# 32 of the 392 gathers of a graph kernel done ahead of its edge stage, into other SBUF slots

## The edit

Half of it concerns the gathers. The IN gathers of tiles 3, 9, 15, ... 189 (32 of 392) are left out of the edge stage. They are done before it, into the 32 row slots of `xs` and `hs`, which now are one tensor. Those into `hs` wait for the last transpose of stage one (`hT_ready`), those into `xs` for `spare_used`, and all are put among the last clears. The loop over tiles now has 12 tiles in its body where it had 4, so that the slot of each tile is known by its place.

Four changes come along. The bias is loaded by SP's queue, first of all, and not by GpSimd's. The VectorE step `split_out` (the low part of the OUT product) comes at the end of its own tile ahead of `split_g`, and not at the start of the next, and ScalarE's order of the two is swapped likewise. The batch-norm scale and shift of the first two groups of stage three are done by VectorE and not by GpSimd. SP loads the first groups of stage three later: four of them behind the first scatter, the four into `xs` behind tile 93.

```diff
 # GpSimd
-            clears(8, 28)
+            clears(8, 21)
+            def gather_ahead(n):
+                nc.gpsimd.indirect_dma_start(
+                    out=ahead_rows[:, n, :], out_offset=None, in_=x,
+                    in_offset=bass.IndirectOffsetOnAxis(ap=gather_cols[:, AHEAD_TILES[n], IN:IN + 1], axis=0)).then_inc(
+                        ahead_in[n // AHEAD_HALF], 16)
+            pool.wait_ge(hT_ready, GROUPS)
+            for n in range(AHEAD_HALF, AHEAD_ROWS):
+                gather_ahead(n)
+                if n % 4 == 3:
+                    clears(17 + n // 4, 18 + n // 4)
+            pool.wait_ge(spare_used, 1)
+            for n in range(AHEAD_HALF):
+                gather_ahead(n)
+                if n % 4 == 3:
+                    clears(25 + n // 4, 26 + n // 4)
             for t in range(SLOTS, GATHERS_AHEAD):
                 for d in range(2):
                     gather(t, d)
-                clears(24 + t, 25 + t)
-            clears(31, CLEARS // CLEARS_AHEAD)
+                clears(25 + t, 26 + t)
...
             def gather(t, d):
+                if d == IN and t in AHEAD_TILES:
+                    return
...
-            scale_rows(Group(0, 0))
-            shift_rows(Group(0, 0))
-            scale_rows(Group(0, 1))
 # SP
+            sp.dma_start(blank[:, 0:H2], b_x2i...to_broadcast([P, H2])).then_inc(bias_in, 16)
...
+            sp.wait_ge(scattered[IN], 16)
-            for group in range(len(x3)):
+            for group in range(SLOTS, len(x3)):
+                load3("x", Group(0, group))
+            sp.wait_ge(g_ready, AHEAD_TILES[AHEAD_HALF - 1] + 1)
+            for group in range(SLOTS):
                 load3("x", Group(0, group))
 # VectorE
             def tile(t, place, b):
-                if is_tile(t - 1):
-                    split_out(t - 1, (b - 1) % SLOTS)
...
+                if is_tile(t):
+                    split_out(t, b)
                 if is_tile(t + 2):
                     split_g(t + 2, (b + 2) % SLOTS)
...
+            for group in range(FIRST_GROUPS):
+                dve.wait_ge(h3_ready, group * 2 + 2)
+                h = h3[group][:, :, :]
+                v.tensor_tensor(h, h, A_rows[:], ALU.mult).then_inc(first_scaled, 1)
+                dve.wait_ge(first_scaled, group + 1)
+                v.tensor_tensor(h, h, C_rows[:], ALU.add).then_inc(first_ready, 1)
```

More of the change, by code:

```diff
@@ L148, in build @@
         C_rows = sb("C_rows", [P, ROWS, D])
-        xs = sb("xs", [P, SLOTS, ROWS, D])
-        hs = sb("hs", [P, SLOTS, ROWS, D])
+        node_rows = sb("node_rows", [P, 2 * SLOTS, ROWS, D])
+        xs, hs = node_rows[:, 0:SLOTS], node_rows[:, SLOTS:2 * SLOTS]
+        ahead_rows = node_rows[:].rearrange("p b r f -> p (b r) f")
+        AHEAD_ROWS = 2 * SLOTS * ROWS
+        AHEAD_HALF = AHEAD_ROWS // 2
+        PERIOD = 12
+        AHEAD_AT = (3, 9)
+        AHEAD_TILES = [PERIOD * (n // 2) + AHEAD_AT[n % 2] for n in range(AHEAD_ROWS)]
+        assert PERIOD % SLOTS == 0 and AHEAD_TILES[-1] < TILES
         spare = [xs[:, k // 2].rearrange("p r f -> p (r f)")[:, (k % 2) * H2:(k % 2 + 1) * H2] for k in range(2 * SLOTS)]
@@ L261, in build @@
         gathered = [sem(f"gathered_{b}") for b in range(SLOTS)]
+        ahead_in = [sem(f"ahead_in_{half}") for half in ("xs", "hs")]
         cols_ready, idxT_ready = sems("cols_ready idxT_ready")
@@ L277, in build @@
             "h3_ready h3T_ready h3T_hi h3T_lo own_ready gates_in gates_ready")
+        first_scaled, first_ready = sems("first_scaled first_ready")
         bn_scaled, bn_h_ready, diff_ready, gated_ready, mixed, summed = sems(
@@ L298, in tiles_ahead, with later_place, in_ahead, in_rows @@
             for t in range(-AHEAD, 0):
-                step(t, -1, t % SLOTS)
+                step(t, divmod(t, PERIOD), t % SLOTS)
         def over_tiles(engine, step):
[L303 to L309, removed]
+            for t in range(PERIOD):
+                step(t, (0, t), t % SLOTS)
+            with engine.Fori(1, TILES // PERIOD - 1) as i:
+                for k in range(PERIOD):
+                    step(i * PERIOD + k, (i, k), k % SLOTS)
+            for t in range((TILES // PERIOD - 1) * PERIOD, TILES):
+                step(t, divmod(t, PERIOD), t % SLOTS)
+        def later_place(place, n):
+            turn, k = place
+            return turn + (k + n) // PERIOD, (k + n) % PERIOD
+        def in_ahead(place):
+            turn, k = place
+            return k in AHEAD_AT and not (isinstance(turn, int) and turn * PERIOD + k not in AHEAD_TILES)
+        def in_rows(place, b):
+            if not in_ahead(place):
+                return xg[IN][b]
+            turn, k = place
+            return ahead_rows[:, bass.ds(turn * len(AHEAD_AT) + AHEAD_AT.index(k), 1), :].rearrange("p a f -> p (a f)")
+        def gathers_done(place, b):
+            turn, k = place
+            if isinstance(turn, int):
+                return sum(1 if t in AHEAD_TILES else 2 for t in range(b, turn * PERIOD + k + 1, SLOTS))
+            per_turn = sum(1 if t in AHEAD_AT else 2 for t in range(b, PERIOD, SLOTS))
+            return turn * per_turn + sum(1 if t in AHEAD_AT else 2 for t in range(b, k + 1, SLOTS))
         def is_tile(t):
@@ L375, in shifted, with in_first @@
                 return Pair(self.unit, self.pos + k)
+        FIRST_GROUPS = 2
         FIRST = Pair(0, 0)
         LAST = Pair(UNITS, 2 * (GROUPS - UNITS * UNIT) - 1)
+        def in_first(group):
+            return isinstance(group, int) and group < FIRST_GROUPS
         def is_first(step):
@@ L392, in load1 @@
                 sp.dma_start(x1_double[k % SLOTS], x_doubles[k]).then_inc(x_in[k % SLOTS], 16)
+            sp.dma_start(blank[:, 0:H2], b_x2i.rearrange("(q n) -> q n", q=1).to_broadcast([P, H2])).then_inc(bias_in, 16)
             for k in range(SLOTS // 2):
@@ L440, in _ @@
         def _(pool):
-            pool.dma_start(blank[:, 0:H2], b_x2i.rearrange("(q n) -> q n", q=1).to_broadcast([P, H2])).then_inc(bias_in, 16)
             nc.gpsimd.memset(ident[:], 0.0)
@@ L507, in _ @@
                     gather(t, d)
-                clears(24 + t, 25 + t)
-            clears(31, CLEARS // CLEARS_AHEAD)
+                clears(25 + t, 26 + t)
+            assert GATHERS_AHEAD + 25 == CLEARS // CLEARS_AHEAD
             for k, (r, n) in enumerate(REST_CLEARS):
@@ L527, in shift_rows @@
             def shift_rows(g3):
-                pool.wait_ge(bn_scaled, g3.index + 1)
+                pool.wait_ge(bn_scaled, g3.index + 1 - FIRST_GROUPS)
                 h = rows3(g3, h3, g3.h_slot)
@@ L537, in nodes3 @@
             def nodes3(g3):
-                if g3.shifted(1).there:
+                if g3.shifted(1).there and not in_first(g3.index + 1):
                     shift_rows(g3.shifted(1))
@@ L635, in deviation, with relu @@
                 nc.scalar.activation(e_std[:, b, :], e_mv[:, b, :, 1], ACT.Sqrt, bias=eps_col[:]).then_inc(estd_ready, 1)
-            def relu(t, b, d):
+            def relu(t, place, b, d):
                 if d == IN:
@@ L640, in relu @@
                     before(act, gT_ready, t, SLOTS)
-                ins = nc.scalar.activation(g[:, b, d, :], xg[d][b], ACT.Relu, bias=e_b[:, b, d:d + 1], scale=e_r[:, b, d:d + 1])
+                rows = xg[OUT][b] if d == OUT else in_rows(place, b)
+                ins = nc.scalar.activation(g[:, b, d, :], rows, ACT.Relu, bias=e_b[:, b, d:d + 1], scale=e_r[:, b, d:d + 1])
                 if d == OUT:
@@ L653, in split_g, with tile @@
                 nc.scalar.copy(gT_hi[:, b], gT_ps[b % 2]).then_inc(gT_hi_ready, 1)
-            def tile(t, turn, b):
+            def tile(t, place, b):
                 if is_tile(t + 3):
-                    relu(t + 3, (b + 3) % SLOTS, IN)
+                    relu(t + 3, later_place(place, 3), (b + 3) % SLOTS, IN)
                 if is_tile(t - 1):
@@ L660, in tile @@
                 if is_tile(t + 3):
-                    relu(t + 3, (b + 3) % SLOTS, OUT)
+                    relu(t + 3, later_place(place, 3), (b + 3) % SLOTS, OUT)
                 if is_tile(t + 2):
@@ L668, in tile @@
                     deviation(t + 4, b)
+                if is_tile(t):
+                    split_out(t, b)
                 if is_tile(t + 2):
                     split_g(t + 2, (b + 2) % SLOTS)
-                if is_tile(t):
-                    split_out(t, b)
             save_constants()
@@ L675, in _ @@
             over_tiles(act, tile)
-            tile(TILES, TILES // SLOTS, 0)
+            tile(TILES, divmod(TILES, PERIOD), 0)
             def relu3(p):
@@ L868, in split_s, with spread_of @@
                                        s_ps, ALU.mult, ALU.add).then_inc(s4_ready, 1)
-            def spread_of(t, turn, b):
-                dve.wait_ge(gathered[b], turn * 32 + 32)
+            def spread_of(t, place, b):
+                dve.wait_ge(gathered[b], gathers_done(place, b) * 16)
+                for half in range(2):
```

(21 more changed lines are left out.)

## The computation

```python
h = relu(layernorm(x))                           # over each row
f = (h - mean) * rsqrt(var + EPS) * gamma + beta # batch norm over the 50000 nodes
feat_in, feat_out = f @ W_in + b_in, f @ W_out + b_out
a_in  = segment_sum(feat_in[src]  * iw[:, None], dst, N)
a_out = segment_sum(feat_out[dst] * ow[:, None], src, N)
xi = concatenate((a_in, a_out), 1) @ W_x2i + b_x2i
hh = f @ W_h2h
gate = sigmoid(xi[:, :D] + hh[:, :D]); new = tanh(xi[:, D:] + hh[:, D:])
out = x + new + gate * (f - new)
```

## The kernel as it stood

| | before |
|---|---|
| median of 3 runs | 2362.58 us (2361.41 to 2366.45) |
| profiled execution, its own time | 2361.37 us |
| its span in the profile | 2359.7 us |
| busy: PE, DVE, ACT, POOL | 90%, 91%, 65%, 75% |
| DMA, 0 to 340 us | 98 to 101% busy, about 410 GB/s |
| DMA, 500 to 1500 us (edge stage) | 80% busy, 124 GB/s |
| POOL in that stretch | 403.28 and 403.32 us of each 500 us |
| DVE in that stretch | 455.74 and 455.82 us of each 500 us |

### Its profile

The page is one execution under the profiler, slowest core; times in us unless marked ns, Lnnn a source line. Parts: engine busy times, 40 slices in busy tenths (PEclk is TensorE's granted clock), DMA queues, the critical chain, the costliest instruction groups (busy, mean ns, idle before and its releaser), DMA issues.

```text
span 2359.7 us, 39665 instructions
## 1 busy us (share of the span) xinstructions
PE 2114.7 (90%) x9840; PEld 1595.4 (68%) x9840; DVE 2144.2 (91%) x7502; ACT 1544.9 (65%) x3065; POOL 1766.6 (75%) x1208
## 2 busy tenths in 40 slices
PE   3666655999999999999999999996999998999997
PEld 2455533777777777777777777774777776777775
DVE  6999984999999999999999999994999999999998
ACT  4777753666666666666666666665777666777664
POOL 3211123888888888888888888886999999999998
PEclk8655567999999999999999999998999999999999
DMA  9999998778877777777788887887799888999885
GB/s 384 422 424 416 413 392 337 123 124 124 124 124 124 125 123 125 124 124 125 123 125 122 125 123 124 124 123 130 246 297 305 290 292 280 296 302 294 296 291 183
DMA packets 141111, 517.19 MB, mean 219 GB/s; under 512 B 20248, under 2 KB 20764, under 8 KB 109904
## 3 DMA queue, kind: packets, MB, share of 16 engines
q0 software_dynamic: 90176, 257.89, 52.7%
q1 hardware_dynamic: 50832, 258.12, 31.7%
HBM read 258.94 MB, written 256.98 MB: 219 GB/s over the span
## 4 chain that ended last, share of the span: by engine, by line
DMA 48%; POOL 31%; issue 12%; DVE 6%; PE 1%; POOLq 1%; ACT 0%; DVEq 0%; ACTq 0%
DMA pre_gates<-pres,rows_u 33%; DMA pre_gates<-pres 15%; POOL pres L481 9%; POOL hs L525 4%; POOL pre_gates L495 4%; POOL g L535 3%; POOL hs L530 3%; POOL M L525 2%; POOL merge L535 2%; POOL M L530 2%; POOL more_results L535 2%; DVE gT_lo L973 1%; DVE g L999 1%; DVE g L994 1%; DVE psum L982 1%
## 5 line engine op out<-in xcount | busy, mean ns | idle before, releaser
L495 POOL DMA_INDIRECT pre_gates<-pres,rows_u x392 | 616.9, 1574 | 145.5 <-issue 120.1
L481 POOL DMA_INDIRECT pres<-in_x,gather_cols x392 | 387.6, 989 | 119.7 <-DMA pre_gates<-pres,rows_u 95.0
L1105 PE MATMUL psum<-Wh_hi,gT_hi 128*128 128x512 f32 (+1 forms) x782 | 325.6, 416 | 6.5 <-DVE g L1004 1.4
L1105 PE MATMUL psum<-M_hi,gT_hi 128*128 128x512 f32 x784 | 327.7, 418 | 0.0
L1107 PE MATMUL psum<-M_hi,gT_lo 128*128 128x512 f32 x784 | 311.6, 397 | 0.0
L1106 PE MATMUL psum<-M_lo,gT_hi 128*128 128x512 f32 x784 | 310.8, 396 | 0.0
L1107 PE MATMUL psum<-Wh_hi,gT_lo 128*128 128x512 f32 (+1 forms) x782 | 310.1, 397 | 0.0
L1106 PE MATMUL psum<-Wh_lo,gT_hi 128*128 128x512 f32 (+1 forms) x782 | 310.0, 396 | 0.0
L1067 PE MATMUL psum<-ident,hs 128*128 128x128 f32 (+1 forms) x782 | 184.0, 413 | 124.9 <-ACT hs L557 124.8
L621 ACT COPY pres<-psum 128x512 f32<-128x512 f32 x196 | 115.0, 587 | 253.2 <-DVE in_lo L855 253.2
L460 POOL DMA_DIRECT2D pre_gates<-pres x93 | 50.8, 547 | 294.4 <-DMA pre_gates<-pres 294.4
(11 more groups left out here) (177 smaller groups left out, 5590.6 us busy)
## 6 DMA issues: line engine op xcount, KB each, us to landing
pre_gates<-pres POOLq DMA_DIRECT2D x98, 1024.0 KB, 12.2
pres<-pre_gates SPq DMA_DIRECT2D x97, 1024.0 KB, 6.1
xs<-in_x SPq DMA_DIRECT2D x50, 512.0 KB, 7.8
out<-g SPq DMA_DIRECT2D x49, 512.0 KB, 7.0
xs<-in_x SPq DMA_DIRECT2D x24, 1024.0 KB, 9.2
pres<-in_x SPq DMA_DIRECT2D x24, 1024.0 KB, 9.2
Wx<-in_x SPq DMA_DIRECT2D x24, 512.0 KB, 7.7
out<-merge SPq DMA_DIRECT2D x24, 512.0 KB, 7.0
```

The source lines that it names most:

```text
L481: nc.gpsimd.indirect_dma_start(out=xg[d][t % SLOTS], out_offset=None, in_=x, in_offset=bass.IndirectOffsetOnAxis(ap=gather_cols[:, t, d:d ...
L495: nc.gpsimd.indirect_dma_start(out=pre, out_offset=bass.IndirectOffsetOnAxis(ap=rows_u[:, t % SLOTS, d:d + 1], axis=0), in_=pre_new[d][t % ...
L1105: mm(to, left_hi, right_hi, start=first, stop=False)
```

## Expected

It took GpSimd, then VectorE, to pace the edge stage and DMA to limit the stretch before it. A first scatter 35 us later, less 19 us in the loop and 4 us in stage three, gave 12 us slower: 2374 us, 2352 to 2391 us.

## On the chip

The edit cost 2.7% of the run time.

The changed kernel takes 2425.97 us (median of 4 runs, 2422.91 to 2428.03) where the kernel before takes 2362.14 us: 1.0266 times as long, 95% interval 1.025 to 1.0282, or 64 us slower. Its profiled execution took 2422.91 us with a span of 2421.3 us, 61.6 us more than before.

A forecast was written before the change was run, and what follows sets the result against it.

The forecast's parts named there:

- GpSimd sets the pace before, and 32 gathers less bring it to 6.14 us a tile: Edge stage: GpSimd takes 6.36 us a tile; 32 fewer gathers take 41 us off its work, or 6.14 us a tile.
- VectorE will hold the stage at 6.19 to 6.28 us a tile, which gives back 15 to 32 us, 19 us in the sum: Edge stage: VectorE limits the new pace to 6.19 to 6.28 us a tile, giving back 15 to 32 us, 19 taken.
- The upper bound of 6.28 us: Edge loop: slowest new pace forecast per tile, with 0.08 us of wait each beside VectorE's 6.19 us.
- the 13.2 us: Edge loop: VectorE's wait ahead of its row statistics in 158 tiles, taken as ended by gathers, 0.08 us each.
- The held-back clears cost 27 us: Before the first scatter: 11 clears held until stage one's last transpose move 27 us of DMA time behind it.
- The gathers cost DMA 20 us more, and moved loads and bias give back 12 us: Before the first scatter: 32 gathers add 10 to 32 us, say 20; moved loads return 10 us, earlier bias about 2.
- 436 us forecast: Edge stage start: the first scatter comes about 35 us later, near 436 us.
- Stage three gains 4 us from VectorE's share at its start: Stage three's start: first transposes need not wait for GpSimd's last scatters, which brings about 4 us.
- Moving `split_out` removes no VectorE work: Edge stage: moving this step to its own tile's end takes no work off VectorE.

## Looking back

### Why the prediction was wrong

The forecast was 2374 us, 12 us slower than before, and the kernel took 2426 us. The direction was right and the size was not.

The main cause of the slowdown is the edge loop's body of 12 tiles in the place of 4. At each of the 13 jumps back from the end of the body to its start, VectorE, the engine that paces the stage, stands for 2.4 to 4.2 us with no instruction to do, and at 7 of them again for 0.6 to 1.1 us. At the jump looked at closely TensorE is idle for 4.2 us meanwhile and comes back at a granted clock of 0.56. That is 5.1 us a jump, 66.5 us in all. Not all of it is lost against a kernel without the jumps: with the changed kernel's loop cut to 4 tiles, or written out without a loop, 43 and 44 us of the 64 us went away, because delays of 18 to 20 us come to light there that don't show between the jumps. With a body of 12 tiles as the only change to the kernel before, the time rose by 29 us, since GpSimd, which sets the pace there, catches up during the stalls; with a body of 8 it rose by 73 us. The other 20 us of the slowdown are a first scatter that comes 30 us later and 3 us more to tile 5, less 7 to 9 us won from tile 5 to tile 195 and 3 to 5 us in stage three.

What VectorE lacks in these stalls is read from the queues that carry instructions. Between 500 and 1500 us they move 7 packets with a body of 4, 87 with a body of 12 and 97 with one of 8, and in each stall at least one packet arrives, mostly 1.6 to 1.8 us before VectorE goes on. The trace doesn't say for which engine a packet is, so that VectorE waits for just these packets is inferred. The Trainium skill, in "Runtime: NRT & Kernel Launch", section "Instruction fetch mechanics", says that fetching runs ahead in sequence only, and that a taken branch to a target outside the two pages at hand waits for a DMA of the target page. The runs agree. The written-out code fetches the most (108 packets) and doesn't stall, a body of 4 hardly fetches (7 to 13 packets) and doesn't stall, and bodies of 8 and of 12 stall at each jump.

Point by point:

- *GpSimd sets the pace before, and 32 gathers less bring it to 6.14 us a tile.* This was right in kind. After the change, tiles away from the jumps were at VectorE's pace of 6.19 us. The size was a little off. 6.36 us a tile was taken between scatters from the very first on; by VectorE's steps from tile 5 to tile 195 it was 6.33 us, so that at 6.19 us a tile no more than 26.9 us could be had.
- *VectorE will hold the stage at 6.19 to 6.28 us a tile, which gives back 15 to 32 us, 19 us in the sum.* Here the prediction failed. The mean of all 190 tiles was 6.53 us, and the stage took 37.6 us more from tile 5 to tile 195, not 19 us less. The step applied the distance of two tiles from straight code ahead of the loop to every tile of a loop whose body the change had made three times as long. The diff showed this, and no term of the sum stood for the jumps. The give-back was too large even without them: written out, or with a body of 4, the changed kernel took 6.30 and 6.28 us a tile and won 7 and 9 us for the 19. Gathers still landed late there. From 500 to 1500 us VectorE waited 13.8 and 7.7 us for them, where it had waited 9.1 us in the kernel before. 4 to 5 us of that are two tiles during which SP loads the four groups into `xs`. The upper bound of 6.28 us also rested on a misreading: the 13.2 us are all the idle time ahead of the row statistics, of which gathers ended 9.1 us.
- *The held-back clears cost 27 us.* Right in kind, and 3 us too much. With GpSimd's wait for the last transpose as the only change to the kernel before, the first scatter came 24.1 us later and the run took 24 us more.
- *The gathers cost DMA 20 us more, and moved loads and bias give back 12 us.* That is 8 us net, where 5.6 us was left by subtraction. The price of the gathers and the gain of the moved loads weren't run by themselves. The first scatter came at 430.8 us for 436 us forecast. A cost of the moved loads that the sum put at nothing shows behind it. From the first scatter to tile 5 the three kernels with these loads took 24.5 to 24.7 us, and the four without them 21.3 to 22.0 us; the other parts of the change differ between these groups too.
- *Stage three gains 4 us from VectorE's share at its start.* From the last scatter on, the changed kernel is 5.8 us shorter. The first transposes started at 1704.2 us, 2.6 us before the last scatter, where they had started 6.5 us behind it. No run had this part alone, but the three kernels that have it took 714.5 to 717.0 us from the last scatter on, and the four without it 720.3 to 722.9 us.
- *Moving `split_out` removes no VectorE work.* Right, as far as the 6.19 us a tile before and after show it. The last tile's way to its scatter became 3.2 us shorter, from 13.9 to 10.8 us, but not by this move. With the long body alone it was 8.6 us, and in the changed kernel without a loop or with a body of 4 it was 15.3 and 13.3 us. It goes with the stalls, in which GpSimd catches up.

Without the jumps the changed kernel took 2382 and 2383 us, 8 to 9 us above the forecast and inside its range, but this nearness is in part luck: a first scatter some 5 us earlier than forecast stood against a give-back that was 10 to 12 us too large. It is still 0.8% slower than before, because the first scatter is 30 us late and the pace can't give that back.

### What to carry to other kernels

Lengthening a loop's body isn't free even when it saves branches. Look at the first instruction of a turn for idle time put down to "issue", and at the packets of the instruction queues in the loop's stretch. If they are near zero, keep the body at that length. If the body must be longer, the price goes by the jump (4.0 to 5.1 us each here), so fewer jumps should cost less; of the ways to that only the loop written out was tried for this kernel. And work put on a queue ahead of a stage must not make that queue wait while its other work is what the stage waits for: here a wait for free slots held back clears that had no need of the slots, and this wait alone cost 24 us.

### What the runs showed of the hardware

- A jump back cost the edge stage 5.1 us with a body of 12 tiles in the changed kernel, 4.0 us with 12 and 5.0 us with 8 in the kernel before, and nothing that shows with 4. Instruction packets between 500 and 1500 us were 7 with 4 tiles in the kernel before, 97 with 8 and 87 with 12. In each stall one or two of them arrived. Where between 4 and 8 tiles the border lies wasn't tried.
- Straight code of 196 tiles fetched 108 instruction packets in that stretch, with at most 0.3 us of VectorE idle put down to "issue".
- After an idle stretch of 4.17 us TensorE was granted 0.56 of its clock for about 4 us, and 1.00 before and after.
- Four loads of 512 KB in the edge stage, in the run without a loop, went with two tiles of 8.17 and 9.20 us, in which VectorE waited 1.88 and 2.92 us for a gather. With a body of 4 in the changed kernel the two tiles took 7.76 and 8.94 us.
